# Graph network: compacting the edge list within partitions and laying nodes across partitions

### What is the reference?

```python
x = normal((100000, 16))
_s, _d = randint((25000,), 0, 100000), randint((25000,), 0, 100000)
_loop = arange(100000)
src = concatenate([_s, _d, _loop]); dst = concatenate([_d, _s, _loop])   # 150,000 edges
_o = argsort(dst, stable=True); src = src[_o]; dst = dst[_o]
...
h = max(layernorm(x), 0)
# first network: two-layer MLP on the ends of each edge -> Householder maps,
# messages scaled by 1/sqrt(deg[src]*deg[dst]), added at src and at dst
x = x + L0(h, edges)
h = max(layernorm(x), 0)
# second network, 128 wide
y = relu(h @ W_enc0 + b) @ W_enc1 + b
for _ in range(3):
    msg = (y @ W_conv)[row] * norm[:, None]      # edges, and one more loop per node
    y = layernorm(y + segment_sum(msg, col) + b_conv) * g + b
x = x + relu(y @ W_dec0 + b) @ W_dec1 + b
```

### What does the change do?

Each partition now takes 1,172 consecutive edges, padded to 1,184 with self edges. It packs (distance to move, node) into one word and moves kept edges and self edges to the front of two lists, in 11 steps of 1, 2, 4, ... places. The loop processes 8 kept columns and 16 self columns per block and runs only as many blocks as the fullest partition needs. The self edges are counted from steps (sign of key minus slot) whose differences are taken afterwards. Node n now sits at partition n mod 128, slot n div 128: x is copied into that order, and the last layer stores its result rows into the output, with no copy after it.

```diff
         self.PAD = self.NP - 1
+        self.PAD_ROW = (self.PAD % P) * self.S + self.PAD // P
         self.TRASH = self.NP
-        self.L = -(-E // (P * ET)) * ET
+        self.L = -(-E // (P * 2 * ET)) * 2 * ET
+        self.L_BITS = self.L.bit_length()
+        self.TURNS = self.L // ET
         self.PAIRS = -(-E // (2 * ET * P))
         self.CAP = (self.PAIRS + 1) * 2 * ET * P
...
+        chunk = -(-z.E // P)
+        full = z.E // chunk
+        rest = z.E - full * chunk
+        tiles = z.N // P
+        last_rows = z.N - tiles * P
...
-            sp.dma_start(T["x"][0:z.N, :], x[:, :]).then_inc(zeroed, 16)
-            left = z.NP - z.N
-            sp.dma_start(T["x"][z.N:z.NP, :].rearrange("(p c) f -> p (c f)", c=D0), zero[0:left // D0, 0:D0 * D0]).then_inc(zeroed, 16)
+            by_part = T["x"][0:z.NP, :].rearrange("(p s) f -> p s f", s=S)
+            sp.dma_start(by_part[:, 0:tiles, :], x[0:tiles * P, :].rearrange("(t p) f -> p t f", p=P)).then_inc(zeroed, 16)
+            sp.dma_start(by_part[0:last_rows, tiles, :], x[tiles * P:z.N, :]).then_inc(zeroed, 16)
+            sp.dma_start(by_part[last_rows:P, tiles, :], zero[last_rows:P, 0:D0]).then_inc(zeroed, 16)
+            gap = S - tiles - 1
+            sp.dma_start(by_part[:, tiles + 1:S, :], zero[:, 0:gap * D0].rearrange("p (t f) -> p t f", f=D0)).then_inc(zeroed, 16)
             sp.wait_ge(items_ready, 1)
             def body(i):
                 for h in range(2):
                     if not isinstance(i, int):
-                        sp.wait_ge(self_ready, i * (2 * ET) + (h - 1) * ET)
-                    c = (2 * i + h) * ET
-                    sp.dma_start(keyb[h][:, :, :], keys[:, bass.ds(c, ET), :]).then_inc(keyb_ready[h], 16)
+                        sp.wait_ge(used, i * (2 * ET) + (h - 1) * ET)
+                    sp.dma_start(keyb[h][:, :], feed[:, bass.ds(2 * i + h, 1), :].rearrange("p t k -> p (t k)")).then_inc(keyb_ready[h], 16)
                     if not isinstance(i, int):
                         sp.wait_ge(packed[h], i * (16 * ET))
-                    sp.dma_start(itemb[h][:, :, :], item[:, bass.ds(c, ET), :]).then_inc(itemb_ready[h], 16)
-            turns(sp, body, TURN)
-            if NB % 2:
-                sp.wait_ge(self_ready, (NB - 2) * ET)
-                sp.dma_start(keyb[0][:, :, :], keys[:, L - ET:L, :]).then_inc(keyb_ready[0], 16)
-                sp.wait_ge(packed[0], TURN * 16 * ET)
-                sp.dma_start(itemb[0][:, :, :], item[:, L - ET:L, :]).then_inc(itemb_ready[0], 16)
+                    sp.dma_start(itemb[h][:, :, :], item[:, bass.ds((2 * i + h) * ET, ET), :]).then_inc(itemb_ready[h], 16)
+            live_turns(sp, body, turns_left, BODIES)
...
+                    pool.wait_ge(filled, 64)
+                    wait_apart(pool, itemb_ready[h], 16 * (i + 1), K["passed"])
+                    for j in range(ET):
+                        pool.indirect_dma_start(
+                            T["edges"][:, :], bass.IndirectOffsetOnAxis(ap=itemb[h][:, j, 0:1], axis=0),
+                            itemb[h][:, j, 1:3], None, bounds_check=z.CAP - 1, oob_is_err=False,
+                        ).then_inc(packed[h], 16)
+            more = live_turns(pool, body, turns_left, BODIES)
...
+                        for u in range(2 - j % 2):
+                            key = 4 * ET + 2 * j + u
+                            last = nc.scalar.activation(loop_slot[j % RING][:, u, :], K["steps"][:, :], ACT.Sign,
+                                                        bias=keyb[h][:, key:key + 1], scale=-1.0)
+                        last.then_inc(levels_ready, 1)
+            live_turns(act, body, turns_left, BODIES)
...
+            st.link(v.tensor_tensor(kept[:, :], ends[:, 0, :], ends[:, 1, :], ALU.not_equal))
+            st.link(v.tensor_tensor_scan(before[:, :], K["onesL"][:, :], kept[:, :], 0.0, ALU.mult, ALU.add))
+            st.link(v.tensor_copy(count[:, 0:1], before[:, L - 1:L]))
+            v.tensor_scalar(count[:, 1:2], count[:, 0:1], -1.0, float(L), ALU.mult, ALU.add).then_inc(totals, 1)
+            st.link(v.scalar_tensor_tensor(word[:, 0, :], column[:, :], 1.0, before[:, :], ALU.add, ALU.subtract))
+            st.link(v.tensor_tensor(word[:, 0, :], word[:, 0, :], kept[:, :], ALU.mult))
+            st.link(v.scalar_tensor_tensor(word[:, 1, :], kept[:, :], 1.0, before[:, :], ALU.is_lt, ALU.mult))
+            st.link(v.tensor_copy(moved[:, :, :], word[:, :, :]))
+            st.link(v.tensor_scalar(moved[:, :, :], moved[:, :, :], NODE_BITS, None, ALU.logical_shift_left))
+            st.link(v.tensor_tensor(loops[0][:, :], moved[:, 1, :], ends[:, 1, :], ALU.bitwise_or))
+            st.link(v.tensor_tensor(moved[:, 0, :], moved[:, 0, :], ends[:, 0, :], ALU.bitwise_or))
+            st.link(v.tensor_copy(moved[:, 1, :], ends[:, 1, :]))
+            a, b = moved, ends
+            for k in range(z.L_BITS):
+                d = 1 << k
+                st.link(v.tensor_scalar(bit[:, :], a[:, 0, :], 31 - NODE_BITS - k, 31, ALU.logical_shift_left, ALU.arith_shift_right))
+                v.tensor_copy(b[:, 1, :], a[:, 1, :])
+                st.link(v.scalar_tensor_tensor(b[:, 0, :], bit[:, :], -1, a[:, 0, :], ALU.bitwise_xor, ALU.bitwise_and))
+                for f in range(2):
+                    last = v.copy_predicated(b[:, f, 0:L - d], bit[:, d:L], a[:, f, d:L])
+                st.link(last)
+                a, b = b, a
+            pair = a
...
+            a, b = loops
+            for k in range(z.L_BITS):
+                d = 1 << k
+                st.link(v.tensor_scalar(bit[:, :], a[:, :], 31 - NODE_BITS - k, 31, ALU.logical_shift_left, ALU.arith_shift_right))
+                st.link(v.scalar_tensor_tensor(b[:, :], bit[:, :], -1, a[:, :], ALU.bitwise_xor, ALU.bitwise_and))
+                st.link(v.copy_predicated(b[:, 0:L - d], bit[:, d:L], a[:, d:L]))
+                a, b = b, a
+            loop = a
...
+            v.tensor_scalar(most_i[:, 0:1], most[:, 0:1], 2.0, -1.0, ALU.mult, ALU.add)
+            st.link(v.tensor_scalar(most_i[:, 1:2], most[:, 1:2], -1.0, None, ALU.add))
+            st.link(v.tensor_tensor(most_i[:, 2:3], most_i[:, 0:1], most_i[:, 1:2], ALU.max))
+            st.link(v.tensor_scalar(most_i[:, 2:3], most_i[:, 2:3], 0.0, None, ALU.max))
+            st.link(v.tensor_scalar(turns_left[:, :], most_i[:, 2:3], (2 * C).bit_length() - 1, None, ALU.logical_shift_right))
...
-            def hot(h, n, first):
-                dve.wait_ge(keyb_ready[h], n)
-                for j in range(ET):
-                    q = j % RING
-                    if not (first and h == 0 and j < RING):
-                        dve.wait_ge(hot_used, hot.base + (ET * h + j + 1 - RING))
-                    v.tensor_scalar(hot_slot[q][:, 0, :], K["iota"][:, 0:S], keyb[h][:, j, 0:1], None, ALU.is_equal)
-                    v.tensor_scalar(hot_slot[q][:, 1, :], K["iota"][:, 0:S], keyb[h][:, j, 1:2], None, ALU.is_equal)
-                    v.tensor_scalar(hot_part[q][:, 1, :], K["iota"][:, 0:P], keyb[h][:, j, 3:4], None, ALU.is_equal).then_inc(hot_ready, 1)
+            st.link(v.tensor_copy(most_i[:, 3:4], base[:, 2:3]))
+            st.link(v.tensor_scalar(K["more"][:, :], most_i[:, 3:4], both.bit_length() - 1, None, ALU.logical_shift_right))
+            st.link(v.tensor_copy(most_i[:, 0:1], K["more"][:, :]))
+            v.tensor_copy(most_i[:, 1:2], turns_left[:, :]).then_inc(items_ready, 1)
+            dve.wait_ge(items_ready, 1)
             def body(i):
-                hot.base = i * (2 * ET)
                 for h in range(2):
-                    hot(h, 16 * (i + 1), isinstance(i, int))
-            turns(dve, body, TURN)
-            if NB % 2:
-                hot.base = TURN * 2 * ET
-                hot(0, 16 * (TURN + 1), False)
+                    dve.wait_ge(keyb_ready[h], 16 * (i + 1))
+                    if not isinstance(i, int):
+                        dve.wait_ge(used, i * (2 * ET) + (h - 1) * ET)
+                    v.tensor_tensor(part[h][:, :, :], along(K["iota"][:, 0:P], 2 * ET), spread(keyb[h][:, 2 * ET:4 * ET], P), ALU.is_equal)
+                    v.tensor_tensor(loop_part[h][:, :, :], along(K["iota"][:, 0:P], 2 * ET), spread(keyb[h][:, 6 * ET:8 * ET], P),
+                                    ALU.is_equal).then_inc(parts_ready, 1)
+                    for j in range(ET):
+                        q = j % RING
+                        if not (isinstance(i, int) and h == 0 and j < RING):
+                            dve.wait_ge(used, i * (2 * ET) + (h * ET + j + 1 - RING))
+                        for f in range(2):
+                            last = v.tensor_scalar(slot[q][:, f, :], K["iota"][:, 0:S], keyb[h][:, f * ET + j:f * ET + j + 1], None, ALU.is_equal)
+                        if j % 2:
+                            key = 4 * ET + 2 * j + 1
```

(163 more changed lines are left out.)

124 lines of the change are left out of this document (42 added, 82 removed).

### What does the profiler show before the change?

How to read it: one execution, slowest core, us unless ns; L and a number is a source line. 1 busy time by engine, 2 the same in 40 slices (tenths; PEclk the granted TensorE clock), 3 DMA queues, 4 the chain that set the end, 5 groups by cost and what they waited for, 6 DMA issues and landing times. The chain is left out here.

```text
span 11681.3 us, 130503 instructions
## 1 busy us (share of the span) xinstructions
PE 6076.2 (52%) x33177; PEld 5085.3 (44%) x33177; DVE 5277.2 (45%) x13859; ACT 3025.9 (26%) x6959; POOL 7822.4 (67%) x5815
## 2 busy tenths in 40 slices
PE   4888863444444445797333345533333554333378
PEld 2444432444444445697333335533332554333356
DVE  5666665333333335743111169921113995111166
ACT  4666750000000001122000046610001663000077
POOL 4777765888888873277888845578886556888700
PEclk9999985555555557898655567765566776565589
DMA  2000002111111112254333345533333554333234
GB/s 79 4 4 4 4 16 49 6 6 6 6 6 6 6 5 69 97 205 161 41 41 41 41 127 193 194 62 41 42 41 68 192 194 122 41 41 41 38 111 134
DMA packets 750379, 755.30 MB, mean 65 GB/s; under 512 B 393311, under 2 KB 602101, under 8 KB 748789
## 3 DMA queue, kind: packets, MB, share of 16 engines
q1 hardware_dynamic: 351477, 574.49, 14.7%
q0 software_dynamic: 389632, 172.35, 14.2%
q10 hardware_dynamic: 9216, 7.84, 0.2%
HBM read 312.13 MB, written 450.46 MB: 65 GB/s over the span
## 5 line engine op out<-in xcount | busy, mean ns | idle before, releaser
L1181 POOL DMA_INDIRECT scratch_acc<-s_total,s_plan x1200 | 1917.7, 1598 | 513.1 <-issue 457.5
L1247 DVE TENSOR_SCALAR s_same<-s_psR,s_plan 128x128 f32<-128x128 f32 x1200 | 432.3, 401 | 3254.5 <-PE s_psR L1223 3254.5
L1223 PE MATMUL s_psR<-k_ident,s_plan 128*128 128x128 f32 x2400 | 554.8, 424 | 1935.2 <-DMA s_plan<-scratch_plan 1935.2
L258 POOL DMA_INDIRECT scratch_edges<-a_itemb x1176 | 1209.9, 1029 | 470.0 <-issue 461.8
L1176 POOL DMA_INDIRECT s_row<-scratch_feat,s_ends x1200 | 1198.1, 998 | 383.8 <-issue 364.2
L401 PE MATMUL a_ps<-a_hot_slot,a_hot_part 128*128 128x392 f16 x7056 | 1295.4, 345 | 286.6 <-DVE a_hot_part L356 285.5
L1223 PEld LDWEIGHTS s_psR<-k_ident,s_plan 128*128 128x128 f32 x2400 | 514.9, 326 | 1967.4 <-issue 999.2
L1261 ACT ACTIVATE s_total<-s_psS 128x1024 f32<-128x1024 f32 x150 | 153.4, 1023 | 3713.5 <-PE s_psS L1230 3713.5
L401 PEld LDWEIGHTS a_ps<-a_hot_slot,a_hot_part 128*128 128x128 f16 x7056 | 688.2, 102 | 894.1 <-DVE a_hot_part L356 344.0
L629 POOL DMA_INDIRECT r_row<-scratch_rows,r_ends x800 | 810.9, 1014 | 372.1 <-issue 197.5
L1495 PE MATMUL v_psY<-k_w_conv,v_newT 128*128 128x128 f32 x3136 | 678.2, 404 | 652.2 <-ACT v_newT L1439 652.2
(11 more groups left out here) (222 smaller groups left out, 13828.8 us busy)
## 6 DMA issues: line engine op xcount, KB each, us to landing
v_acc<-scratch_acc SPq DMA_DIRECT2D x294, 512.0 KB, 3.6
scratch_feat<-v_feat SPq DMA_DIRECT2D x196, 512.0 KB, 3.7
scratch_acc<-v_nacc SPq DMA_DIRECT2D x196, 512.0 KB, 4.4
scratch_feat<-e_feat SPq DMA_DIRECT2D x98, 512.0 KB, 2.7
scratch_acc<-e_acc SPq DMA_DIRECT2D x98, 512.0 KB, 3.5
s_row<-scratch_feat,s_ends POOLq DMA_INDIRECT x1200, 2.6
scratch_acc<-s_total,s_plan POOLq DMA_INDIRECT x1200, 3.3
scratch_edges<-a_itemb POOLq DMA_INDIRECT x1176
```

The costliest lines, as they stand in the source:

```text
L258: pool.indirect_dma_start(T["edges"][:, :], bass.IndirectOffsetOnAxis(ap=itemb[h][:, j, 0:1], axis=0), itemb[h][:, j, 1:3], None, bounds_c ...
L1181: pool.indirect_dma_start(T["acc"][:, :], bass.IndirectOffsetOnAxis(ap=plan[h][:, j, 0:1].bitcast(I32), axis=0), total[h][:, j, :], None, ...
L1223: last = t.matmul(psR[:, j, :], plan[h][:, j, 1:2].to_broadcast([P, P]), K["ident"][:, :], start=True, stop=True)
```

### How fast was the old version?

| | |
|---|---|
| median of 3 runs | 11,682.72 us (11,681.09 to 11,690.46) |
| the profiled execution, its span | 11,681.3 us |
| PE busy | 6,076.2 us, 52% |
| DVE busy | 5,277.2 us, 45% |
| ACT busy | 3,025.9 us, 26% |
| POOL busy | 7,822.4 us, 67% |
| DMA packets | 750,379, of them 393,311 under 512 bytes |
| HBM read, written | 312.13 MB, 450.46 MB |

### Did it help?

Faster: a run takes 6.2% less time than it did.

The kernel after takes 10,961.4 us (median of 4 runs, 10,952.1 to 10,963.0) against 11,681.9 us before (4 runs, 11,680.2 to 11,690.5): a ratio of 0.9381, with a 95% interval of 0.9368 to 0.9395. The forecast was 11,040 us in a range of 10,930 to 11,200. The profiled execution has a span of 10,959.2 us, 722.1 us less than the one before.

The account below looks back on a forecast made before the run. It took GpSimd's scatters to bound the edge loop, with VectorE next. In us: 11,683 - 806 + 105 + 60 + 15 - 30 + 15 = 11,042; predicted 11,040, 8 in 10 between 10,930 and 11,200.

Parts of the forecast that it names:

- The count: Edge loop: the fullest partition keeps an estimated 425 edges, so 27 bodies of 16, 432 columns, run instead of 1,176.
- What bounds the loop: Edge loop: VectorE becomes the bound at 1.7 to 1.9 us a column, above GpSimd's 1.35; 778 us, 806 less.
- The shift steps: Preparation ahead of the edge loop: 11 shift steps of eight ops add 95 us, with the rest of the preparation 105.
- The copy of x in 64-byte pieces: Before the edge loop: 100,000 pieces, 490 us at 78 ns a packet, most likely cheaper; counted at 60 us.
- Skipped bodies: Edge loop: bodies that are skipped cost some 15 us.
- The last copy of the results: End of the kernel: the final copy, about 30 us with DMA at 0.92, goes away.
- The output stores in 64-byte pieces: Decoder: 98 output stores in 64-byte pieces mostly fit beside the decoder; counted at 15 us.
- The way to slower that the forecast named: Small pieces at 78 ns in both places (+350, +250 us), loop at half clock (1,183 us): 11,970 us; slower 0.04.

### Why the prediction held, and which of its steps did not

The range held the time (10,961 us against 11,040 forecast), and the direction and main cause are as forecast: **the edge loop runs over 432 columns instead of 1,176.** It fell from 1,566.6 to 712.8 us. With the same loop made to run over all 1,184 columns it took 1,951 us and the kernel 12,172 us, 477 us more than before: per column the new loop is dearer (1.65 us against 1.33), so in the edge loop nothing but the count pays.

- **The count.** The forecast estimated that the fullest partition keeps about 425 edges, so that 27 turns of the loop ("bodies") of 16 columns run. The trace has 432 scatters, which is that.
- **What bounds the loop: this step failed.** The forecast had VectorE take over at 1.8 us a column, with GpSimd below it at the 1.35 us of the old loop. In the new loop GpSimd issues back to back, 1.36 us a scatter and 0.30 between two, 1.65 a column. With one scatter in eight left the loop fell to 643 us; so GpSimd paced it. Two prices were off. VectorE's compares of 784 elements were counted at their duration, 0.43 us; their durations overlap, and four in a row take 1.44 us, so VectorE gets through a block of 8 columns in 11.8 us (two blocks start at 498.3 and 510.1 us), not in 14.4. Besides, the forecast's own terms add up to 1.63 to 1.83 us a column and not to the 1.7 to 1.9 that it wrote; the middle of its terms, 1.73, would have given 747 us. And GpSimd's price was carried over from a loop without wide two-input compares: a scatter that begins beside one is held until the compares end. With these compares built once only, a scatter is back at 1.04 us. The two errors pull in opposite directions and leave 713 us against 778, 65 us less; as the old loop had been taken 17 us too long, the saving came out 48 us above the forecast. The size of the miss is thus in part luck: with only VectorE's price put right (1.48 us a column) and GpSimd's left at 1.35, the same reasoning gives 637 us, 76 too few.
- **The port behind it.** The Trainium skill, "SBUF — State Buffer", section "Who interferes with whom", says that a VectorE instruction with two SBUF inputs contends with a GpSimd instruction that reads SBUF, and that the later one to start is blocked until the first has finished. The trace agrees: a scatter begun inside the first of two such compares, which follow each other without a gap, lasted 4.76 us and ended 0.84 us after the second one; the scatters around it, with only one-input compares beside them, last 0.97 to 1.06. No run here tells the second input from the width of 2,048.
- **The shift steps.** Moving the kept edges to the front was forecast at 95 us, with the rest of the preparation 105; the first compare of the loop starts 91 us later. Near enough: 11 steps of at most 5.8 us for pairs and 3.7 for the self list, 98 us in all; the rest of the preparation became 7 us shorter where 10 more were counted.
- **The copy of x in 64-byte pieces.** Counted at 60 us, it cost none. SyncE issued it in 91.0 us, by 189.0 us, and it had landed by 190.6, while VectorE prepared until 224.7; with x copied in one piece the loop starts no earlier (228.2 against 227.4 us). The bound of 78 ns a packet came from a queue whose packets were 1,634 bytes in the mean (574.49 MB in 351,477); here 100,000 pieces over 16 engines took 92.6 us, 15 ns each. The term was mis-sized because the mean of a mixed queue was taken for a small packet, and because what ran beside the copy was not set against it.
- **Skipped bodies.** The 47 turns of the loop that no partition needs were counted at 15 us: TensorE stood 32 us between its last loop matmul and its next one, 0.68 us a turn, and with all turns run this gap was gone. The way to the next stage's first load is 36 us longer in all.
- **The output.** The last copy of the results, which the change drops, was counted at 30 us; the time from the last result to the end fell by 22.3. The output stores in 64-byte pieces were counted at 15 us, and the decoding stage did get 28.7 us longer, but not by them: with 512-byte stores it still took 512.2 us, 2.6 less. The 15 us were counted for another cause than the one that cost the time, so it is luck that they cover half of it. What is slower is TensorE: its granted clock is 0.90 over 400 us of this stage where it was 1.00, and its widest matmuls take 700 ns in the mean where they took 593, while the operations of ScalarE and VectorE last about as long as before. The kernel before with only a pause of 46.6 us ahead of the stage shows the same (514.9 us at 0.91), so neither the layout nor the stores are needed for it. Why the kernel after meets it with no pause is open: shown, by that one run, is that the clock depends on what goes ahead of the stage or when it starts, not which of the two. The kernel after and five variants of it, in which the first result comes at moments from 10,326 to 11,650 us, all needed 512 to 516 us; the kernel before, in which it comes at 11,170, needed 486.
- **The way to slower that the forecast named.** Small pieces at 78 ns each in both places and a loop at half clock would have given 11,970 us. Neither came: the pieces of x went at 15 ns each, the output stores cost 2.6 us at most, and TensorE's granted clock in the loop was 0.96.

Sum of the misses in us: -60 (copy of x), -48 (loop), -14 (preparation), +21 (skipped bodies and end of the stage), +14 (decoder), +8 (final copy), -2 (rest), together -81; the forecast of 11,042 less 81 is 10,961.

### What carries over to other kernels?

Where only some entries of a list matter and a loop pays per column whatever the column holds, compact first and bound the loop by the fullest partition: about 100 us of shifts on VectorE bought 744 columns here. Price the engine that is to bound a loop next by the spacing of its instructions in a row, not by their durations, and do not carry GpSimd's price for an indirect transfer into a loop that adds wide two-input VectorE operations. Before a difference in a later stage is put down to the change, look at the granted clock of that stage in both traces, and try whether a mere pause ahead of it does the same.

### What did the runs show of the hardware that was not expected?

- GpSimd's scatter beside two compares of 2,048 elements: 4.76 us instead of 1.0, or two scatters of 1.90 us where one falls beside each compare; as a mean over the loop 1.36 us against 1.04 with the compares left out.
- The same decoding stage takes 486 us at a granted clock of 1.00, and 514.9 us at 0.91 once a pause of 46.6 us stands ahead of it; in the kernel after and its variants it takes 512 to 516 us with no pause. The longest of its widest matmuls lasts 1,062 ns and the typical one 592, 1.8 times less. The Trainium skill, "TensorE: Matmul & The Clock Gate", section "What's actually happening", has the clock at one of two levels, 1.2 and 2.4 GHz, and none between. The two durations are near that ratio; as an estimate from that page's levels, 0.90 is the upper one for four fifths of the time and the lower one for one fifth.
- 100,000 pieces of 64 bytes from HBM to HBM went through in 92.6 us, with SyncE busy issuing them for 91.0 us.
- A turn of a loop that is skipped still costs TensorE 0.68 us (32 us for 47).
